# One exponential for each bank of media scores, a memory copy on two engines, and new orders

## The diff under test

The second head group of the media layers leaves the form with one exponential a head for that with one exponential a bank; the cross- and self-attention of layer 1 keep theirs. In layer 0 the projected memory was copied by ScalarE in one piece of 128 x 512; now ScalarE copies the transposed half, scaled by 1/16, and VectorE the other half, with a wait for ScalarE's. The scores then come scaled, and the negated maximum comes from the reduction itself. Fillers go from 25 to 8. The bank of every use and the order of the steps on TensorE, ScalarE, VectorE and GpSimd are new; the transfers and their order are unchanged.

The core of the diff (the orders of the media layers, of the weight splits and the table of banks are left out):

```diff
-BY_HEAD = {"second": (1,), "media": (1,)}
+BY_HEAD = {"second": (1,), "media": ()}
...
-FILLER = {("rope", 0): 2, ("v1.2", 0): 2, ("t1", 1): 2, ("v0.3", 0): 1, ("cd", 1): 1, ("q0.2", 1): 1, ("t1.2", 1): 2,
-          ("x2T.2", 0): 1, ("xT.3", 0): 1, ("xT.3", 1): 1, ("s0.3", 0): 1, ("q1.3", 1): 1, ("t1.3", 1): 2,
-          ("x2T.3", 0): 2, ("x2T.3", 1): 3, ("w10.3", 1): 2}
+FILLER = {("s", 1): 2, ("pv0", 0): 1, ("v1.3", 0): 2, ("t1.2", 0): 1, ("pv0.2", 0): 1, ("x2T.2", 0): 1}
...
                 pe.wait_ge(s_load["xT"], 16)
-                read(pe, "mem", g)
+                n, _, before, _ = counts["mem", g]
+                pe.wait_ge(drained[n], before + 1)
...
                 ps, done = fill(pe, "mc", g)
                 read(pe, "t", g)
+                read(pe, "mem", g)
...
             l0_read(0)
-            l1_ckv(0)
             l0_probs(1)
             l0_gate(0)
+            l1_ckv(1)
+            l0_gate_x(1)
             l0_read(1)
-            l0_gate_x(1)
+            setup_rope(0)
             l0_gate(1)
-            l1_ckv(1)
...
             def l0_memory(g):
                 ps, done = full(act, "mem", g)
-                copy(mem[g], ps[:]).then_inc(done, 1)
+                nc.scalar.activation(mem[g][:, 0:D], ps[:, 0:D], ACT.Copy, scale=1.0 / 16.0).then_inc(done, 1)
...
             def l0_exp(g):
-                act.wait_ge(s0[g]["nb"], 1)
+                act.wait_ge(s0[g]["max"], 1)
                 ps, _ = full(act, "s", g)
-                nc.scalar.activation(ps[:, 0:P], ps[:, 0:P], ACT.Exp, scale=1.0 / 16.0, bias=mx[0][g][:, 0, 1:2],
+                nc.scalar.activation(ps[:, 0:P], ps[:, 0:P], ACT.Exp, bias=mx[0][g][:, 0, 0:1],
...
+            def l0_memory(g):
+                n, _, before, _ = counts["mem", g]
+                dve.wait_ge(drained[n], before + 1)
+                ps, done = full(dve, "mem", g)
+                nc.vector.tensor_copy(mem[g][:, D:2 * D], ps[:, D:2 * D]).then_inc(done, 1)
+
             def l0_max(g):
                 ps, _ = full(dve, "s", g)
-                nc.vector.tensor_reduce(mx[0][g][:, 0, 0:1], ps[:, 0:P], AX.X, ALU.max).then_inc(s0[g]["max"], 1)
-                dve.wait_ge(s0[g]["max"], 1)
-                nc.vector.tensor_scalar(mx[0][g][:, 0, 1:2], mx[0][g][:, 0, 0:1], -1.0 / 16.0, None, ALU.mult).then_inc(s0[g]["nb"], 1)
+                nc.vector.tensor_reduce(mx[0][g][:, 0, 0:1], ps[:, 0:P], AX.X, ALU.max, negate=True).then_inc(s0[g]["max"], 1)
 
...
-            l0_max(0)
             l0_normalise(0)
+            context(0)
             l0_max(1)
-            context(0)
+            l0_memory(0)
             l0_normalise(1)
             setup_pos()
+            l0_memory(1)
+            l0_fused(0)
+            l1_ckv(1)
             setup_shares()
...
             w_high(1, 6)
-            l1_ckv(1)
...
             l1_rsqrt(1, 0)
             kv_low(3, 0)
             kv_low(3, 1)
+            w_low(1, 0)
+            w_low(1, 1)
+            l1_cspread(0)
+            w_low(1, 2)
+            w_low(1, 3)
             kv_low(3, 2)
             kv_low(3, 3)
-            l1_cspread(0)
-            w_low(1, 0)
-            w_low(1, 1)
-            w_low(1, 2)
-            w_low(1, 3)
             w_low(1, 4)
+            l1_rsqrt(0, 1)
             w_low(1, 5)
-            l1_rsqrt(0, 1)
-            w_low(2, 0)
             w_low(1, 6)
-            w_low(2, 1)
             w_low(1, 7)
+            l1_cspread(1)
+            l1_rsqrt(1, 1)
             w_low(1, 8)
-            l1_rsqrt(1, 1)
-            l1_cspread(1)
+            w_low(1, 9)
             l1_rsqrt(0, 2)
-            w_low(2, 2)
-            w_low(2, 3)
-            w_low(1, 9)
             w_low(1, 10)
             w_low(1, 11)
+            w_low(2, 0)
             w_low(1, 12)
```

More of the change, by code:

```diff
@@ L760, in _ @@
             l0_read(0)
-            l1_ckv(0)
             l0_probs(1)
             l0_gate(0)
+            l1_ckv(1)
+            l0_gate_x(1)
             l0_read(1)
-            l0_gate_x(1)
+            setup_rope(0)
             l0_gate(1)
-            l1_ckv(1)
-            setup_rope(0)
-            m_k(2, 0, 1)
+            m_k(2, 1, 0)
+            l1_ckv(0)
+            m_v(2, 0, 0)
+            m_k(2, 1, 1)
+            l1_xT(0)
             m_v(2, 1, 1)
             m_v(2, 1, 0)
-            l1_xT(0)
+            m_k(2, 0, 1)
             m_v(2, 0, 1)
[L774 to L777, removed]
             l1_qk(0, 0)
             l1_qk(0, 1)
-            l1_qk(1, 1)
[L781 to L786, removed]
+            l1_xT(1)
+            l1_v(0)
+            l1_qT(0, 0)
+            l1_qT(0, 1)
+            l1_qk(1, 0)
+            l1_s(0, 0)
+            l1_s(0, 1)
+            l1_qT(1, 0)
+            l1_qk(1, 1)
+            l1_v(1)
+            l1_pT(0, 0)
             l1_qT(1, 1)
[L788 to L791, removed]
+            l1_pv(0, 0)
             l1_s(1, 0)
             l1_pT(0, 1)
-            l1_pT(0, 0)
             l1_s(1, 1)
-            l1_pv(0, 0)
             l1_pv(0, 1)
@@ L799, in _ @@
             l1_dense(0, 1)
-            l1_v(1)
-            m_k(3, 0, 0)
+            m_k(3, 1, 1)
             l1_pT(1, 0)
+            m_v(3, 0, 0)
             l1_x2T(0)
+            l1_pv(1, 0)
             l1_pT(1, 1)
             l1_cq(0)
-            l1_pv(1, 0)
+            m_v(3, 1, 0)
             l1_cs(0)
@@ L809, in _ @@
             l1_dense(1, 0)
-            m_v(3, 0, 1)
+            m_k(3, 0, 0)
             l1_dense(1, 1)
+            m_k(3, 0, 1)
             l1_cpT(0, 0)
-            m_v(3, 1, 0)
+            m_k(3, 1, 0)
             m_v(3, 1, 1)
@@ L816, in _ @@
             l1_cpv(0, 0)
+            l1_cpv(0, 1)
             l1_x2T(1)
-            l1_cpv(0, 1)
             l1_cd(0)
             l1_cq(1)
-            m_k(3, 1, 0)
+            m_k(2, 0, 0)
             l1_cs(1)
             l1_x3T(0)
-            m_k(2, 0, 0)
-            l1_gu(0, 1)
[L826 to L830, removed]
+            m_v(3, 0, 1)
+            l1_gu(0, 0)
+            l1_cpT(1, 0)
+            l1_cpT(1, 1)
+            l1_cpv(1, 0)
+            l1_cpv(1, 1)
+            l1_gu(0, 1)
             l1_cd(1)
@@ L850, in _ @@
             m_q(2, 1, 1)
-            m_pT(2, 0, 1)
             m_s(2, 1, 0)
             m_pT(2, 0, 0)
+            m_pv(2, 0, 0)
+            m_pT(2, 0, 1)
+            m_s(2, 1, 1)
             m_pv(2, 0, 1)
-            m_pv(2, 0, 0)
-            m_s(2, 1, 1)
             m_wo(2, 0, 0)
+            m_pT(2, 1, 0)
             m_wo(2, 0, 1)
-            m_pT(2, 1, 0)
             m_pT(2, 1, 1)
@@ L880, in _ @@
             m_s(3, 0, 0)
+            m_q(3, 1, 0)
             m_q(3, 1, 1)
-            m_q(3, 1, 0)
             m_pT(3, 0, 1)
-            m_s(3, 1, 1)
+            m_s(3, 1, 0)
             m_pT(3, 0, 0)
@@ L887, in _ @@
             m_pv(3, 0, 0)
-            m_s(3, 1, 0)
+            m_s(3, 1, 1)
+            m_pT(3, 1, 0)
             m_wo(3, 0, 0)
             m_wo(3, 0, 1)
-            m_pT(3, 1, 0)
             m_pT(3, 1, 1)
@@ L1117, in w_high @@
                 copy(split_parts(n, i)[0], loaded_chunk(n, i)).then_inc(s_high[n], 1)
-            context(1)
+            l0_memory(0)
             context(0)
-            l0_memory(0)
             l0_memory(1)
             l0_exp(0)
+            context(1)
+            l0_probs(0)
             l0_exp(1)
-            l0_probs(0)
             l0_context(0)
+            l0_tanh(0)
+            l1_ckv(1)
+            l0_squares(0)
             l0_probs(1)
-            setup_gates()
-            l0_tanh(0)
@@ L1130, in _ @@
-            l1_ckv(0)
[L1131 to L1141, removed]
+            kv_high(2, 0)
+            kv_high(2, 1)
+            l0_context(1)
+            l1_squares(0, 0)
+            kv_high(2, 2)
+            kv_high(2, 3)
+            l0_tanh(1)
@@ L1142, in _ @@
+            l1_rows(0, 0)
+            l1_ckv(0)
             w_high(4, 0)
             w_high(4, 1)
-            l1_squares(1, 0)
             w_high(4, 2)
             w_high(4, 3)
+            w_high(4, 4)
             l1_xT(0)
-            w_high(4, 4)
+            l0_squares(1)
             w_high(4, 5)
+            kv_high(3, 0)
+            l1_squares(1, 0)
+            m_k(2, 0, 1)
+            m_v(2, 0, 0)
             l1_rows(1, 0)
-            m_k(2, 1, 0)
-            m_v(2, 0, 0)
-            l1_xT(1)
@@ L1154, in _ @@
[L1154 to L1160, removed]
-            m_v(2, 1, 1)
-            l1_qT(0)
-            m_k(3, 0, 1)
-            l1_ckv(1)
[L1165 to L1171, removed]
+            m_k(2, 1, 1)
+            l1_xT(1)
+            kv_high(3, 1)
@@ L1172, in _ @@
+            l1_v(0)
+            l1_qT(0)
+            kv_high(3, 2)
+            m_v(2, 1, 0)
+            kv_high(3, 3)
+            m_v(2, 0, 1)
+            l1_s(0, 0)
+            l1_s(0, 1)
+            l1_pT(0, 0)
+            l1_qT(1)
+            l1_v(1)
+            m_k(2, 1, 0)
```

(225 more changed lines are left out.)

25 lines of the change are left out of this document (9 added, 16 removed), and 48 rows, old and new, of the table BANK_USES.

## What the kernel has to compute

```python
def _L0_xattn_ref(hidden_states, memory, W_mem, W_gate, b_gate, norm_w):
    ...
    memory_proj = jnp.einsum('bme,de->bmd', memory, W_mem)
    scores = jnp.einsum('bnd,bmd->bnm', hidden_states, memory_proj) / jnp.sqrt(jnp.float32(D))
    attn = jax.nn.softmax(scores, axis=-1)
    memory_context = jnp.einsum('bnm,bmd->bnd', attn, memory_proj)
    gate_input = jnp.concatenate([hidden_states, memory_context], axis=-1)
    gate = jax.nn.sigmoid(jnp.einsum('bnf,df->bnd', gate_input, W_gate) + b_gate)
    fused = hidden_states + gate * memory_context
    return _rmsnorm(fused, norm_w)
...
def _L1_xattn_ref(...):
    ...
    ctx = sdpa(q, k, v, causal=True)
    ...
    hidden_states = residual + attn_out
    ci = rms_norm(hidden_states, ln_post_cross_w)
    cq = heads(ci @ cq_w, NH, CHD)
    ckv = encoder_outputs @ ckv_w
    ...
    hidden_states = hidden_states + cctx @ cdense_w
    mi = rms_norm(hidden_states, ln_post_attn_w)
    v_out = jax.nn.silu(mi @ v_gate) * (mi @ v_up) @ v_down
    l_out = jax.nn.silu(mi @ l_gate) * (mi @ l_up) @ l_down
    hidden_states = hidden_states + jnp.where(vm, v_out, l_out)
    return hidden_states
...
def _L2_xattn_ref(x, media, media_mask, ln_q_g, ln_q_b, Wq, Wkv, Wo, attn_gate, ln_ff_g, ln_ff_b, W1, W2, ff_gate):
    ...
    q = qn @ Wq * scale
    kv = media @ Wkv
    ...
    sim = jnp.einsum('bhid,bhjd->bhij', q, k)
    neg_inf = jnp.finfo(sim.dtype).min
    sim = jnp.where(media_mask[:, None, None, :], sim, neg_inf)
    attn = jax.nn.softmax(sim, axis=-1)
    out = jnp.einsum('bhij,bhjd->bhid', attn, v)
    ...
    x = x + jnp.tanh(attn_gate) * attn_out
    h = layernorm(x, ln_ff_g, ln_ff_b)
    h = jax.nn.gelu(h @ W1, approximate=False) @ W2
    x = x + jnp.tanh(ff_gate) * h
    return x
```

## Where the time went without the edit

| | |
|---|---|
| Time, median of 2 runs | 186.55 us (186.27 to 186.82) |
| The profiled execution | 188.19 us, span 186.4 us on the slowest core (182.0 to 186.4 us) |
| TensorE matmul, busy | 164.5 us (88%), 2181 instructions |
| VectorE, busy | 120.5 us (65%), 267 instructions |
| ScalarE, busy | 121.2 us (65%), 353 instructions |
| GpSimd, busy | 85.7 us (46%), 94 instructions |
| The chain that ended last | PE 39%, DVE 19%, ACT 19%, issue 10%, POOL 7%, DMA 3% |

### One profiled run, no edit

One profiled execution on the slowest core, in us unless ns is written; L12 is line 12 of the kernel. 1 busy time (PEld: TensorE's weight loads), 2 busy tenths in 40 slices (PEclk: granted clock), 3 DMA queues, 4 the chain that ended last, 5 costly groups with the idle time before them and its releaser, 6 DMA issues.

```text
span 186.4 us, 5473 instructions; the slowest of 8 cores (182.0 to 186.4 us)
## 1 busy us (share of the span) xinstructions
PE 164.5 (88%) x2181; PEld 129.1 (69%) x2181; DVE 120.5 (65%) x267; ACT 121.2 (65%) x353; POOL 85.7 (46%) x94
## 2 busy tenths in 40 slices
PE   7589897997988867999998978999899997979994
PEld 3367686774563646976983767868887886868792
DVE  0072886999968357746478697685465668677441
ACT  3316799766878858477447659777926685838640
POOL 5000441993777676839999694108412100027100
PEclk9969999999999997899999999999999999999999
DMA  6999999999300009200089100000000000000001
GB/s 150 255 288 293 328 347 337 343 272 304 137 4 0 4 0 373 83 4 4 0 288 346 44 4 4 4 2 0 4 4 0 0 4 5 0 4 0 4 0 56
DMA packets 4122, 20.01 MB, mean 107 GB/s; under 512 B 705, under 2 KB 1666, under 8 KB 2178
## 3 DMA queue, kind: packets, MB, share of 16 engines
q1 hardware_dynamic: 4098, 19.67, 32.4%
HBM read 19.41 MB, written 0.26 MB: 106 GB/s over the span
## 4 chain that ended last, share of the span: by engine, by line
PE 39%; DVE 19%; ACT 19%; issue 10%; POOL 7%; DMA 3%; SPq 0%; ACTq 0%; DVEq 0%; POOLq 0%
PE bank_A L397 11%; PE bank_B L397 8%; PE bank_D L397 4%; DMA cst<-in_constants 3%; POOL wA L1814 3%; PE bank_C L397 3%; DVE wA L1536 3%; PE bank_A L719 3%; ACT bank_A L997 3%; DVE e L1477 2%; ACT wA L911 2%; DVE mx L1462 2%; POOL k L344 2%; PE bank_A L531 2%; DVE k L1318 2%
## 5 line engine op out<-in xcount | busy, mean ns | idle before, releaser
L1814 POOL TENSOR_TENSOR wA<-wA 128x512 f16<-128x512 f32 x34 | 39.6, 1180 | 9.1 <-DVE wA L1536 5.5
L1820 POOL TENSOR_TENSOR stats<-stats,neghalf 128x1 f32<-128x1 f32 x8 | 4.4, 550 | 42.5 <-DVE stats L1326 42.5
L1814 POOL TENSOR_TENSOR wB<-wB 128x512 f16<-128x512 f32 x16 | 18.5, 1159 | 4.3 <-ACT wB L911 4.3
L1778 POOL TENSOR_TENSOR stats<-stats,neghalf 128x1 f32<-128x1 f32 x8 | 4.9, 617 | 26.1 <-ACT pT L923 26.1
L911 ACT ACTIVATE wB<-wB 128x512 f16<-128x512 f32 x24 | 14.5, 635 | 0.0
L911 ACT ACTIVATE wA<-wA 128x512 f16<-128x512 f32 x22 | 13.3, 624 | 1.5 <-DMA wA<-in_w 1.5
L1536 DVE CAST wA<-wA 128x512 f16<-128x512 f32 x18 | 11.6, 665 | 0.3 <-POOL wA L1814 0.3
L397 PE MATMUL bank_A<-wA,k 128*128 128x512 f16 x36 | 8.6, 379 | 0.3 <-DVE k L1526 0.3
L911 ACT ACTIVATE pT<-bank_A 128x512 f32<-128x512 f32 (+1 forms) x9 | 5.0, 561 | 5.6 <-PE bank_A L531 5.6
L397 PE MATMUL bank_A<-wB,at 128*128 128x256 f16 x72 | 8.6, 272 | 0.1
L397 PEld LDWEIGHTS bank_D<-k,wA 128*128 128x128 f16 x144 | 8.2, 98 | 0.5
(11 more groups left out here) (350 smaller groups left out, 467.6 us busy)
## 6 DMA issues: line engine op xcount, KB each, us to landing
wA<-in_w SPq DMA_DIRECT2D x7, 1024.0 KB, 7.9
wB<-in_w SPq DMA_DIRECT2D x6, 1024.0 KB, 9.1
wA<-in_w SPq DMA_DIRECT2D x2, 1536.0 KB, 21.0
wA<-in_w SPq DMA_DIRECT2D x1, 768.0 KB, 17.5
w<-in_w_gate SPq DMA_DIRECT2D x1, 512.0 KB, 7.2
w<-in_first SPq DMA_DIRECT2D x1, 256.0 KB, 2.8
xT<-in_x_T SPq DMA_DIRECT2D x1, 256.0 KB, 3.2
x<-in_x_rows SPq DMA_DIRECT2D x1, 256.0 KB, 7.0
```

The source lines that it names most:

```text
L1778: nc.gpsimd.tensor_tensor(stats[g][:, 9:10], stats[g][:, 6:7], neghalf[:], ALU.pow).then_inc(sems["r"], 1)
L1814: nc.gpsimd.tensor_tensor(lo, loaded_chunk(n, i), hi, ALU.subtract).then_inc(s_split[n], 1)
L1820: nc.gpsimd.tensor_tensor(stats[g][:, 9:10], stats[g][:, 8:9], neghalf[:], ALU.pow).then_inc(sM[g]["r"], 1)
```

## A guess before measuring

It took the chain through TensorE, busy 88%, with waits on the softmax, as the bound. Gains of 1, 1, 1 and 0.2 us sum to 3.2, giving 183.3 us; 0.9 given back makes 184.2 us, range 180.6 to 188.0.

## Timing with the edit

New time over old: 0.9895, so faster.

The changed kernel took 184.25 us in the median of 11 executions (183.73 to 184.85). The kernel before took 186.39 us in the median of 10 beside it. The ratio is 0.9895, with a 95% interval of 0.9872 to 0.9919: faster by 1.05%, or 2.0 us. The profiled execution took 183.74 us, its slowest core spans 181.9 us.

The account below looks back on a forecast made before the run.

Parts of the forecast that it names:

- One exponential a bank, 1 us less: Second head group's media banks: new form takes 1.97 us for 2.39 on the chain, 1.7 us at most, counted as 1.
- Fewer fillers, 1 us less: TensorE's fillers go from 25 pieces to 8; three take 0.57 us of the chain's last stretch; counted as 1 us.
- The keys' spread on GpSimd leaves the chain, 1 us less: Layer 1: tile 1's key spread moves ahead of the reciprocal root; TensorE's work hides most of its 3.74 us; counted 1.
- Layer 0, 0.2 us less: Layer 0: separate negation and half the memory copy leave, but the scores wait for the constants; counted as 0.2 us.
- 0.9 us given back as waits: New orders on five engines usually bring back waits the present order had removed; 0.9 us taken off the gain.
- The other side: a fall of the clock: Before layer 3, TensorE idles without 17 fillers, clock drops, VectorE passes queue: about 190.5 us; slower by over 2% 0.13.

## Review

### Why the prediction was right or wrong

The predicted time, 184.2 us, was met (184.25 us), but the sum that led to it was not: only the size of the total was right, and that is luck.

**The main cause of the 2.0 us** is that cores hardly fall to the lower TensorE clock any longer. The time is the slowest core's. Before the change some core fell in every one of 10 executions: 30 of 80 cores lay below a mean granted clock of 0.996, and a core with a fall took 184.2 us where one without took 182.4. After it 3 of 104 did. The slowest core went from 184.4 to 182.6 us in the median, a core without a fall from 182.4 to 181.6: a good half of the gain is the slowest core coming nearer to the others, the rest a shorter path on all.

Taking four filler matmuls out of the changed kernel (two ahead of the second scores of layer 0, two at about 66 us) brought the falls back, 34 of 80, and the time to 186.3 us. Its ratio to the kernel before is 0.9962 (0.992 to 1.0004) where the change has 0.9895. So about two thirds of the gain are gone, 1.2 us by the ratios and 2.0 us by the times, while the cores that didn't fall were as fast as ever (181.4 us).

A second part, shown in the old kernel only, is a load. Seven filler matmuls put into the old kernel removed the falls as well (1 of 80), but left 186.58 us, and ScalarE waited up to 2.7 us for a load of layer 3's weights with layer 2's first step behind it in its list. After a wait of 2.52 us for the load that first step stood at 97.61 us, on a core without a wait at 94.62. The Trainium skill, in "TensorE: Matmul & The Clock Gate", Architectural detail, says that ScalarE and VectorE take their instructions strictly in order, and the trace agrees, with the first step behind the conversion on every core. The kernel before had this wait too, up to 1.52 us on five of eight profiled cores, and the change has it on none. With the conversion moved as well, the old kernel's slowest core went from 184.6 to 183.45 us; the change has 182.6.

The terms of the sum, one by one:

- *One exponential a bank, 1 us less.* This failed, and it was the first term. The lengths were right (0.70, 0.58 and 0.69 us), and so was the work moved between the engines. But a term was priced by the latency of one bank, with the 1.4 us that VectorE gains set aside as work off the chain. That form alone in the old orders made the kernel 2.2% slower (190.73 us), and the new orders with the old form 1.1% slower than before. In attention of the two media layers the matched pairs (old form in the old orders, new form in the new) took 50.02 and 50.12 us, the mixed ones 52.17 and 52.21. Form and orders together brought nothing there; VectorE went from 19% to 26% of the chain.
- *Fewer fillers, 1 us less.* This failed too. Going from 25 to 8 freed no time that can be seen: layer 3's feed-forward stretch, where the prediction saw three of them on the chain, is 0.05 us shorter. What counted were four at new places, which save 1.2 to 2.0 us by being there; the falls that the profile shows point to the two in layer 0.
- *The keys' spread on GpSimd leaves the chain, 1 us less.* The mechanism is there, the 3.74 us are on the chain no longer on any of the eight cores, but layer 1 as a whole is 0.41 us shorter. If all of that is the spread's, the term was oversized by more than half; no run isolates it.
- *Layer 0, 0.2 us less.* It is 0.76 us less on an undisturbed core. The reason given was wrong: the new arithmetic alone changed nothing (ratio 1.003). By the timelines it is the order, as a weight conversion on ScalarE and a weight split on VectorE no longer stand in front of the output; that is read from the traces, and no run isolates it.
- *0.9 us given back as waits.* Layer 2's attention gave 0.62 us back. The trace puts it on VectorE's list: between 105.2 and 120.0 us of the changed kernel the chain stands on VectorE but for one exponential of 0.59 us and stretches of "issue", and the new form's subtractions and sums are among its steps. The first term had set them aside as off the chain. No run isolates the 0.62 us.
- *The other side: a fall of the clock.* It was named as the way to be slower, by the loss of 17 fillers. The mechanism exists: the old orders with all else of the change, the short list among it, had 23 of 32 cores fall and took 190.02 us (the new form alone, with the long list, had 13 of 32 and 190.73 us). But the page of before had it in plain sight: mean clocks of 0.991, 0.991 and 0.982 on three cores, which are 1.5 to 4 us above the other five. That was read as a risk of the change where it was a cost of the kernel before.

Together: on the two undisturbed cores of the profiles 0.76 and 0.41 us less in layers 0 and 1, 0.1 more in the media layers' attention, and the rest, about 0.9 us, between such a core and the slowest one. The two parts aren't independent, as without the four fillers little of the shorter path (181.4 us on a core without a fall) showed in the time. The sum predicted was right by terms that were wrong in both directions.

What stays open: how much the later conversion of layer 3's weights gives in the changed kernel. With it put early again the time was 185.41 us, the ratio 0.9894 (0.981 to 0.9977), and falls of the clock were mixed in (4 of 32 cores, two of them in layer 0 with the fillers in place). Open too is why the old kernel with fillers added has 2.55 to 2.77 us outside the span of its slowest core, where the kernel before and the change have 1.8. It cost those three runs 0.8 to 1.0 us, and it is why their times fell less than their spans.

### What to carry to other kernels

When the time is that of the slowest of several cores, compare the cores before pricing the code: here three of eight ended 1.5 to 4 us late by a lower clock and late loads, and that was worth more than any term of the sum. A change of form and the order of steps around it are one change; each part alone may read as a loss (2.2% and 1.1%) where the pair is level. Before a step that waits for a transfer goes into an in-order list, look at what stands behind it on the core whose load lands last, not on the median one.

### What the runs showed of the hardware

- A core with a fall of TensorE's clock was 1.8 us longer in the median before the change, and 2.3 us longer in the changed kernel without four fillers.
- Little tips it, and it is not certain either way. Two filler matmuls of 0.35 us stand between the scores of layer 0's two tiles in seven of the kernels profiled here, and 2 of their 56 cores fell between 10 and 17 us (both in one execution); in the four kernels without them 11 of 32 did.
- In one execution of the kernel before, the first maximum, which needs the constants, came between 6.83 and 8.49 us on the eight cores. The core that was 1.2 us later there than core 0 was 2.8 us later at layer 0's output, with its clock at 0.50 in between. Lateness alone doesn't decide: in the changed kernel without four fillers a core with its first maximum at 7.42 us fell and one with 8.60 us didn't.
- The three kernels with seven small matmuls added to TensorE's program had 2.55 to 2.77 us of time outside the span of the slowest core in the median, the others 1.8. Nothing in the profile shows where it lies.
